# A two-layer gated cross-attention and mixture kernel: a wait of TensorE moved behind four turns, VectorE's order around it, GpSimd's fetch numbers, and the setup loads on two queues

### Which function is being tuned?

```python
x = x + tanh(g_xattn[0]) * L0_xattn(layernorm(x), ctx, ctx, Wq, bq, ..., bo)
x = x + tanh(g_ffn[0]) * L0_ffn(layernorm(x), Wr, br, W1, b1, W2, b2, gamma, beta, mask)
x = x + tanh(g_xattn[1]) * L1_xattn(layernorm(x), ctx, ctx)   # 16 heads, |i - j| <= 4
x = x + tanh(g_ffn[1]) * L1_ffn(layernorm(x), sim_matrix, gates, q_proj, k_proj, v_proj, o_proj)

# L0_ffn: each token's two best experts; their rows are computed by expert and
# added back, weighted by gate, to the token; then a layer norm.

# L1_ffn, h: hidden states, rw: softmax over the active experts of the router
q = einsum('btc,ech,bte->bth', h, q_proj, rw)      # k and v likewise
scores = einsum('bqh,bkh->bqk', q, k) / sqrt(128)  # causal
ao = einsum('bqk,bkh->bqh', softmax(scores), v)
out = einsum('bth,ehc,bte->btc', ao, o_proj, rw)
```

### What was edited?

TensorE's wait for `ao_lo` moves from ahead of the first turn of the context's probabilities to behind it. VectorE makes ao's low half ahead of the two gated sums, where it stood between them. GpSimd copies the two row numbers of a later tile's fetch at the head of its step, where it did so right ahead of the fetch. At the start, x's first four tiles are loaded first, the sixteen small loads are shared between SyncE's queue and ScalarE's, and the second mixture's q, k and v weights are loaded in twelve pieces of four experts each, two pieces behind each of the context loads, where three whole loads stood ahead of them.

```diff
--- before.py
+++ after.py
@@ -462,9 +462,9 @@
 
             for s in LOOPED:
                 sp.sem_inc(s, C)
-            for dst, src in LOADS:
+            sp.dma_start(xres[:, 0:4, :], x_d[:, 0:4, :]).then_inc(x_in, 16)
+            for dst, src in LOADS[0::2]:
                 sp.dma_start(dst, src).then_inc(loads, 16)
-            sp.dma_start(xres[:, 0:4, :], x_d[:, 0:4, :]).then_inc(x_in, 16)
 
             def load_ctx(k, off):
 
@@ -476,9 +476,7 @@
                 load_ctx(None, i)
             sp.wait_ge(x_in, 16)
             sp.dma_start(xres[:, 4:T, :], x_d[:, 4:T, :]).then_inc(x_in, 16)
-            for e3, w in enumerate((q_proj, k_proj, v_proj)):
-                sp.dma_start(wqkv[:, :, e3, :], w.rearrange("e c h -> c e h")).then_inc(w32_in, 16)
-            sp.dma_start(wo32, o_proj.rearrange("e h c -> h e c")).then_inc(w32_in, 16)
+
             h_rows_d = h_rows.rearrange("(k j p) d -> k p j d", j=2, p=P)
 
             def store_h(at, pair):
@@ -487,9 +485,13 @@
                 sp.dma_start(h_rows_d[at].rearrange("o p j d -> (o p) j d"), pair).then_inc(h_out, 16)
 
             LATE = 4
-            for k in range(LATE):
-                for j in range(2):
-                    load_ctx(None, 2 * k + 2 + j)
+            PIECES = [(wqkv[:, e:e + 4, t, :], w.rearrange("e c h -> c e h")[:, e:e + 4])
+                      for e in range(0, E1, 4) for t, w in enumerate((q_proj, k_proj, v_proj))]
+            PIECES.append((wo32, o_proj.rearrange("e h c -> h e c")))
+            for i in range(2 * LATE):
+                load_ctx(None, i + 2)
+                for dst, src in PIECES[2 * i:2 * i + 2]:
+                    sp.dma_start(dst, src).then_inc(w32_in, 16)
             with sp.Fori(LATE, T // 2 - 1) as k:
                 for j in range(2):
                     load_ctx(k, 2 + j)
@@ -663,12 +665,13 @@
             for s in rows_out_s:
                 pool.wait_ge(s, 16 * XT * (E0 // 2) + C)
 
+            def choose_rows(k, off):
+                after(pool, merged, number(k, off) - 1)
+                pool.sem_inc(taken, 1)
+                pool.tensor_copy(fetch_row[:, off % 2, :], tile(get_row, k, off)).then_inc(fetch_idx, 1)
+
             def fetch(k, off):
                 i = number(k, off)
-
-                after(pool, merged, i - 1)
-                pool.sem_inc(taken, 1)
-                pool.tensor_copy(fetch_row[:, off % 2, :], tile(get_row, k, off)).then_inc(fetch_idx, 1)
                 after(pool, fetch_idx, i + 1)
                 pool.sem_inc(taken, 1)
                 for slot in range(2):
@@ -678,6 +681,8 @@
 
             def step(k, off):
                 n = number(k, off)
+                if k is not None or 0 <= off + 6 < T:
+                    choose_rows(k, off + 6)
                 after(pool, variances, n + 5)
                 pool.tensor_tensor(root[:, :], veps[:, :], powr[:, 0:3], ALU.pow).then_inc(roots, 1)
                 if k is not None or 0 <= off + 4 < T:
@@ -732,6 +737,7 @@
                     step(k, off)
 
             for i in range(2):
+                choose_rows(None, i)
                 fetch(None, i)
             run_steps(pool, -4, T - 1 + SUM_LAG, -SUM_LAG, 6, step_both)
 
@@ -785,7 +791,7 @@
 
             def split_weights():
 
-                dve.wait_ge(w32_in, 64)
+                dve.wait_ge(w32_in, 208)
                 dve.tensor_reduce(widest[:, 0:1], wqkv, AX.XYZ, ALU.max, apply_absolute_value=True)
                 dve.tensor_reduce(widest[:, 1:2], wo32, AX.XY, ALU.max, apply_absolute_value=True)
                 dve.drain()
@@ -1204,6 +1210,11 @@
                 dve.drain()
                 if has(-1):
                     dve.tensor_scalar(tile(rw, k, off - 1), gpr[:, :], grec[:, 0:1], None, ALU.mult)
+                if has(-1 - E_LAG):
+
+                    after(dve, ao_s, m)
+                    dve.scalar_tensor_tensor(aoT[:, 1, :], psT[:, 0:P], ao_scale[:, 0:1], aoT[:, 0, :],
+                                             ALU.mult, ALU.subtract).then_inc(ao_lo, 1)
                 if has(5):
 
                     j = (off + 1) % 2
@@ -1211,11 +1222,6 @@
                     dve.wait_ge(fetched_s[j], (n + 5 - j) * 16 + 32)
                     dve.scalar_tensor_tensor(moe[:, :], fetched[:, j, 0, :], gt[:, 0:1], tile(hres, k, off + 5), ALU.mult, ALU.add)
                     dve.drain()
-                if has(-1 - E_LAG):
-
-                    after(dve, ao_s, m)
-                    dve.scalar_tensor_tensor(aoT[:, 1, :], psT[:, 0:P], ao_scale[:, 0:1], aoT[:, 0, :],
-                                             ALU.mult, ALU.subtract).then_inc(ao_lo, 1)
                 if has(5):
                     dve.scalar_tensor_tensor(moe2[:, :], fetched[:, j, 1, :], gt[:, 1:2], moe[:, :], ALU.mult, ALU.add).then_inc(merged, 1)
                 dve.drain()
@@ -1224,6 +1230,8 @@
 
         @block.scalar
         def _(act):
+            for dst, src in LOADS[1::2]:
+                act.dma_start(dst, src).then_inc(loads, 16)
             act.wait_ge(loads, 16 * len(LOADS))
             act.activation(tg[:, :], g_sb[:, :], ACT.Tanh).then_inc(tanhs, 1)
             act.activation(sig[:, :], sig[:, :], ACT.Exp, scale=-1.0).then_inc(tanhs, 1)
@@ -1627,10 +1635,10 @@
                         pe.matmul(psS[:, g, 0:2 * P], ident_bf[:, :], band4[:, :, :], start=True, stop=True, skip_group_check=True)
                     score_products(False)
 
-                after(pe, ao_lo, upto(m - 1, T))
                 if has(0):
                     turn_probs(T + n, off % 2, 0)
 
+                after(pe, ao_lo, upto(m - 1, T))
                 after(pe, kT_w, upto(T + n + 2, 2 * T))
                 after(pe, qx_w, upto(2 * T + 2 * n + 4, 4 * T))
                 after(pe, hT_s, upto(T + n - 1, 2 * T))
```

### What did one profiled run look like?

The page is one execution under the profiler, slowest core; times in us unless marked ns, Lnnn a source line. Parts: engine busy times, 40 slices in busy tenths (PEclk is TensorE's granted clock), DMA queues, the critical chain, the costliest instruction groups (busy, mean ns, idle before and its releaser), DMA issues.

```text
span 2007.6 us, 53196 instructions
## 1 busy us (share of the span) xinstructions
PE 1696.0 (84%) x15277; PEld 1307.1 (65%) x15277; DVE 1422.8 (71%) x4591; ACT 1165.6 (58%) x3374; POOL 1014.8 (51%) x1504
## 2 busy tenths in 40 slices
PE   3976999980028887689999999999999999999996
PEld 2875888870017776566766777776767776677763
DVE  2787888866891112678888888888888888888762
ACT  2866888860003332346666666666676666666754
POOL 3222333330004443526667776676766677666564
PEclk9997999985558998589999999999999999999999
DMA  5000000000005463111011111011110011110000
GB/s 184 14 20 16 21 22 25 22 23 11 11 13 68 91 81 54 34 21 23 19 20 24 24 24 23 17 23 24 24 24 20 19 24 24 24 21 18 13 5 7
DMA packets 91187, 58.81 MB, mean 29 GB/s; under 512 B 16768, under 2 KB 82688, under 8 KB 91136
## 3 DMA queue, kind: packets, MB, share of 16 engines
q1 hardware_dynamic: 84480, 44.57, 7.6%
q0 software_dynamic: 6656, 13.64, 6.7%
HBM read 44.28 MB, written 13.89 MB: 29 GB/s over the span
## 4 chain that ended last, share of the span: by engine, by line
PE 52%; DVE 16%; ACT 13%; issue 7%; DVEq 4%; DMA 3%; POOL 2%; SPq 1%; ACTq 0%; POOLq 0%
PE psP L1605 13%; PE psO L1447 11%; ACT arena L1339 9%; PE psR L1439 7%; DVE xsT L1095 4%; PE psS L1567 3%; PE psS L1679 3%; PE psS L1431 2%; ACT pT L1236 2%; DVEq L1198 2%; DVE arena L937 2%; PE psR L1577 2%; DMA rows_in<-h_rows,token 2%; PE psO L1577 2%; PE psP L1500 1%
## 5 line engine op out<-in xcount | busy, mean ns | idle before, releaser
L1605 PE MATMUL psP<-w,xsT 128*128 128x384 f16 x3072 | 542.0, 327 | 2.3 <-DVE aoT L1217 1.1
L1605 PEld LDWEIGHTS psP<-w,xsT 128*128 128x128 f16 x3072 | 298.1, 98 | 187.2 <-issue 2.1
L713 POOL TENSOR_TENSOR arena<-arena 128x512 f32<-128x512 f32 x192 | 339.4, 1768 | 35.4 <-POOL arena L713 20.8
L1339 ACT ACTIVATE arena<-psS,rwz 128x128 f32<-128x128 f32 x1024 | 278.8, 402 | 70.3 <-PE psS L1679 64.3
L1447 PE MATMUL psO<-vx,pT 128*64 128x18 f32 x4096 | 241.6, 215 | 1.2 <-ACT pT L1236 1.2
L1447 PEld LDWEIGHTS psO<-vx,pT 128*64 128x64 f32 x4096 | 228.7, 141 | 5.1 <-issue 1.5
L1236 ACT COPY pT<-psR 128x512 f32<-128x512 f32 x256 | 151.8, 593 | 137.2 <-PE psR L1439 136.8
L659 POOL DMA_INDIRECT rows_in<-h_rows,token x80 | 75.7, 946 | 242.2 <-DVE token L1054 144.3
L1439 PE MATMUL psR<-ident,es 128*128 128x128 f32 x1024 | 170.8, 291 | 32.2 <-DVE aoT L1217 17.5
L777 DVE TENSOR_REDUCE mx<-psS 128x16 f32<-128x1024 f32 x128 | 156.8, 1225 | 35.0 <-issue 15.5
L1679 PE MATMUL psS<-wo,aoT 128*128 128x512 f16 x768 | 178.5, 383 | 0.9 <-DVE aoT L1217 0.9
(11 more groups left out here) (300 smaller groups left out, 3277.9 us busy)
## 6 DMA issues: line engine op xcount, KB each, us to landing
ctok<-in_ctx_dram SPq DMA_DIRECT2D x128, 64.0 KB, 1.8
vdup<-in_ctx_dram SPq DMA_DIRECT2D x128, 64.0 KB, 3.0
expert_rows<-rows_out SPq DMA_DIRECT2D x40, 128.0 KB, 1.9
h_rows<-hres SPq DMA_DIRECT2D x32, 128.0 KB, 1.8
arena<-in_L_ffn_W_dram SPq DMA_DIRECT2D x16, 256.0 KB, 4.1
out_dram<-result SPq DMA_DIRECT2D x64, 64.0 KB, 2.3
fetched<-expert_rows,fetch_row POOLq DMA_INDIRECT x128, 3.6
rows_in<-h_rows,token POOLq DMA_INDIRECT x80, 4.1
```

The source lines that it names most:

```text
L713: pool.tensor_tensor(z[:, 0:4, :], z[:, 0:4, :], z[:, 4 * c:4 * c + 4, :], ALU.add).then_inc(z_half, 1)
L1339: w = act.activation(z[:, e, :], psS[:, c, (e % 4) * DM:(e % 4 + 1) * DM], ACT.Copy, scale=rwz[:, off % 2, e:e + 1])
L1605: w = pe.matmul(psP[:, 0:3 * DM], xsT[:, buffer, x_part, e, :], w16[:, w_part, e, :], start=(e == 0 and part == 0), stop=(e == E1 - 1 and ...
```

### What were the times without the change?

| | before |
|---|---|
| time, median of 3 | 2007.7 us (2004.44 to 2008.87) |
| the profiled execution | 2009.47 us, span 2007.6 us |
| TensorE busy | 1696.0 us (84%) |
| VectorE busy | 1422.8 us (71%) |
| ScalarE busy | 1165.6 us (58%) |
| GpSimd busy | 1014.8 us (51%) |
| 20 to 60 us: TensorE busy | 24.81 of 40 us |
| 870 to 1400 us: TensorE, VectorE busy | 516.70, 433.41 of 530 us |
| 1400 to 1960 us: TensorE, VectorE, ScalarE, GpSimd busy | 546.84, 449.59, 375.57, 374.84 of 560 us |

### What did the forecast say?

TensorE was taken to bound the last stage, some 1,100 us. About 19 us from ao's wait, nothing from the early copy and 9 us from setup sum to 28 us: 1980 us expected, between 1970 and 1992.

### Faster or slower?

New time over old: 1.0704, so slower.

| | before | changed kernel |
|---|---|---|
| time, median | 2007.38 us (4 runs) | 2149.71 us (4 runs, 2142.61 to 2151.44) |
| ratio, 95% interval | | 1.0704 [1.0677, 1.0731] |
| span of the profiled execution | 2007.6 us | 2140.6 us |
| TensorE, VectorE busy | 1696.0, 1422.8 us | 1787.7, 1509.5 us |
| granted clock, last stage | 1.00 | 0.91 from 1000 to 1800 us |

The change made the kernel 7% slower. The start is sooner, as these two lines of the timeline after show (the answers to the earlier trace rows; start us, length us, what): VectorE begins at 15.87 us, let go by GpSimd's constants, and the third context tile is turned at 35.80 us with no wait, where it was 45.05.

What follows compares the result with a forecast made beforehand.

Steps and rivals of the forecast that it cites:

- VectorE has room: Last stage: VectorE can take the new order, since it waits 59.0 us there for the context products.
- The old wait of 0.42 us, put at 19 us: Last stage: TensorE's wait each step for ao's low half goes; 17.5 x 1.1, about 19 us gained.
- The early copy: nothing: Last stage: row numbers copied early by GpSimd take no time from TensorE; effect nothing.
- The prediction's way to the slower side: GpSimd's moved fetches and sums stretch VectorE; TensorE waits 0.6 us a step over 64 steps, near 2018 us; chance 0.05.
- The start, put at 9 us: Setup: two load queues and weights in pieces behind the context loads gain 9 us in all.
- ended by GpSimd's constants as forecast: Start: with two queues GpSimd's constants, not the last small load, end VectorE's wait; about 3 us.
- where 5 was counted: Start: of TensorE's 5.86 us lost to a context tile behind the large weight loads, 5 us gained.
- products at a low clock: Start: 1 us gained for products that ran at the low clock behind TensorE's pause for the context tile.

### Why was the prediction wrong?

**The main cause.** The prediction gave 1980 us, faster; the kernel took 2149.7, slower by 7.04%. The loss comes from two kinds of work that meet. The gated sums are VectorE's two sums in each step that add a fetched row, weighted by its gate, to the token (`moe`). The adds are GpSimd's sums of the output products (`arena`). VectorE's new order brought them together: with ao's low half moved ahead of both gated sums, and nothing else changed, the kernel took 2146.8 us against 2007.3. In matching steps that order puts the second gated sum 0.20 us later behind VectorE's squares, 0.66 us ahead of the adds where it was 0.85. A sum that took 0.35 us then takes 1.2 to 2.1, and ends about 0.15 us behind the add beside it. That the meeting is the cause, and not the order as such, is shown by the run with the whole change in which GpSimd waited for the second sum ahead of its adds: no stretched sum in 51 of 53 steps, and 1988.2 us, 0.93% faster than before.

The gated sums have two inputs in SBUF, `fetched` beside `hres` or `moe`, and so have the adds. The Trainium skill, page "SBUF — State Buffer", section "Who interferes with whom", says of this: "A DVE instruction with two SBUF inputs contends with a GpSimd instruction that reads SBUF". The trace agrees: the stretched sums end with the adds, while ao's low half, the maxima and the shifted scores, which take one input from PSUM, keep their 0.35, 1.22 and 1.23 us beside adds. The Trainium skill, the same page "SBUF — State Buffer", section "SBUF: two separate sides", says that whichever of the two starts first has the ports for its whole instruction and the other is blocked. The traces agree in part. Of the changed kernel's 90 stretched sums from 900 to 1900 us, 81 began while an add ran. But the sum at 1173.37 us in the run with the new order alone is shown as starting 0.66 us ahead of the add that it waited out, and many like it; there the measurement decides, and the first start in the profile doesn't say who is held.

**"VectorE has room": this step failed.** The prediction took the 59 us that VectorE waits at the context products, 1.1 us in a step, as room for the new order. The two sums grew by some 1.8 us a step, and the delay reaches TensorE by another path, on which there was no such room: through maxima, exponentials and the copy of q and k. TensorE stood 62.6 us at the causal scores in 1000 us, where it had stood for 0.2, while VectorE still waited 33.4 us at the context products. The prediction read VectorE's durations as fixed while it moved them in time against GpSimd.

**TensorE's clock, not in the sum.** Behind those stands the granted clock fell, to 0.63 in one stretch of the output products, between the levels of 1.2 and 2.4 GHz, where it had been 1.00. The output products alone took 77.7 us more in the run (256.2 against 178.5). This and 69.3 us of stands at the causal scores in the whole last stage, less 17.5 for the old wait and 12.6 for the start, are 117 of the 133 us by which the span grew. The context's value products (122.9 against 111.9 us) and the causal scores themselves (30.3 against 25.0) make up about the rest. The slow products also help to keep the loop going, by what the trace of the new order alone shows, though no run took them away by themselves. There they took 4.45 us in place of 2.76, VectorE's low half of the shares and its squares came late, GpSimd's fetches were over by then, and the adds met both sums in the next step.

**The old wait of 0.42 us, put at 19 us: right mechanism, wrong size.** With TensorE's wait alone moved behind the four turns the kernel took 2000.1 us, 7.2 less. The wait is gone, but it held 17.5 us and not 19, since its 54 times from 900 to 1900 us were all that the stage had. And TensorE comes sooner to the band scores and waits there for VectorE's low half of the shares: its weight load stands 9.1 us in 28 steps, where it had been 1.3 in 3. An undisturbed step fell by 0.16 us, from 17.77 to 17.61, and not by 0.32. This small move was all that this part of the change needed; VectorE's reordering, meant to make the low half ready, was not needed for it.

**"The early copy: nothing": wrong.** Put into the kernel before by itself, GpSimd's early copy of the row numbers cost 46.6 us (2054.2). GpSimd's fetches end about 0.5 us sooner against VectorE's squares, so its adds start sooner, and the second sum took 1.71 us in the middle where it took 0.34. The prediction's way to the slower side named this very meeting, fetches and sums of GpSimd moved until VectorE's operations stretch. But it hung it on the copy alone, let TensorE wait for the shares' low half, where it waited for the copy of q and k, and gave it 0.6 us a step, 2018 us and 5 chances in 100. The step grew by 2.8 us.

**The start, put at 9 us: right mechanism, too low.** VectorE began 3.19 us sooner, ended by GpSimd's constants as forecast. The third context tile came 9.25 us sooner, so 6.1 us more, where 5 was counted. From there to its first turn of `osb` TensorE took 5.94 us in place of 8.75, so 2.8 us, where the prediction had 1 for products at a low clock; the products did run slower there before (the value products 3.20 us against 1.83), though the row of the granted clock shows 1.00. The weight scan began 12.6 us sooner. The run with GpSimd's wait for the second sum ahead of its adds was 19.2 us faster than before, which is about those 12.6 us and the 7.2 of the moved wait.

What stays open is when the clock falls behind a stand, since the length of the stand alone does not decide it. With the early copy alone 24 stands took 0.58 to 0.66 us, and the output products were slow (4.3 to 4.5 us in place of 2.76) behind 12 of them. Of stands of 1.03 to 1.08 us, slow products followed 19 of 26 in the changed kernel and 1 of 22 with VectorE's new order alone.

### What carries over to other kernels?

Before VectorE or GpSimd work is moved by some tenths of a microsecond, list the operations on each that read two SBUF tensors and see in the timeline how far apart they run: here a distance that no wait enforced was worth 7%. A few long outliers of an operation in the trace before show that the race already exists (the second gated sum; least, median and longest ns):

```profile
L1220 DVE SCALAR_TENSOR_TENSOR moe<-fetched,gate,moe x64: 340/343/1905, 797.0 to 1857.3; 128x128 f32<-128x128 f32 x64
```

Where the order matters, let one engine wait for the other, which cost nothing measurable here since GpSimd had time, and change one engine at a time, since the part that gains may be the smallest edit.

### What did the runs show of the hardware that was not expected?

- A second sum is caught by an add that the profile shows as starting later. In the traces of all eight kernels, second sums begun 0.68 us or less ahead of the add's shown start were stretched, though they last 0.35 us, and those begun 0.77 us or more ahead were not. GpSimd's spans are rough, and its power always runs right ahead of the first add, so this is a distance in the profile and not a time of the hold.
- First sums don't all keep to this distance. 16 of them, 14 in the run with the early copy alone, began 0.07 to 0.23 us ahead of an add and took 0.35 us; beside 13 of these the add took 1.35 to 1.41 us in place of 1.26. What decides which of the two is held stays open.
- GpSimd is held as well. In the kernel before, its third add, begun 0.28 us behind the start of VectorE's product of the shares (128x2048 elements, two SBUF inputs, 2.28 us), took 3.12 us in place of 1.27.
- GpSimd's power on 128x1 elements, shown beside the second sum from 1404.21 to 1404.79, left it at 0.35 us; the adds of 128x512 elements did not.
- The loop has two lasting ways to run the same code. In the run of the changed kernel with GpSimd's copy put back right ahead of the fetch, steps of 17.5 to 17.8 us lasted from 917 to 987 us, and later steps of 18.7 and 22.3 us took turns, from one late step on.
